# Filler matmuls of ones on TensorE at the change of layers and in the first three chunks of layer 1

## What was changed

A helper multiplies a 128x128 square of ones (bf16) with itself, repeated four times to 512 columns, into bank 3, n times; nobody reads the result. It is called 40 times over between the last matmuls of layer 0 and the first queries of layer 1, behind a wait for the last addition of layer 0's sums. After each of the eight query steps of chunk 0 it is called four times over, and after each of those of chunks 1 and 2 twice over: 40 + 32 + 16 + 16 = 104 matmuls in all.

```diff
+            def keep_busy(n):
+                for _ in range(n):
+                    mm(bank(3), ones_b[:, :], ones_b[:, :].unsqueeze(1).to_broadcast([P, 4, P]), start=True, stop=True,
+                       skip_group_check=True)
 
             def queries(c, u):
...
                 last.then_inc(S["qe_done"], 1)
+                if c < 3:
+                    keep_busy(4 if c == 0 else 2)
                 if u % 2:
                     roles_ahead(role_of, early_regs, G4 * c + k + 1)
...
+            pe.wait_ge(S["a_added"], 3 * C)
+            keep_busy(40)
 
             for c in range(-1, 5):
                 carry(c - 1)
```

## What the kernel has to compute

```python
h = jnp.maximum(_layernorm(x, axis=-1), 0.0)
support = h @ W
x = x + segment_sum(support[src] * edge_weight[:, None], dst) + b      # layer 0

h = jnp.maximum(_layernorm(x, axis=-1), 0.0)                            # layer 1
q, k, v = h @ Wq + bq, h @ Wk + bk, h @ Wv + bv
logits = jnp.sum(q[dst] * k[src], axis=-1) / np.sqrt(HD)                # per edge and head
alpha = softmax of logits over the edges of one dst
sa = (segment_sum(v[src] * alpha, dst) + h @ Wskip + bskip) @ Wo + bo
y = _layer_norm(h + sa, g1, be1)
x = x + _layer_norm(y + relu(y @ W1 + b1) @ W2 + b2, g2, be2)
```

## Baseline

| | |
|---|---|
| time, median of 3 | 1269.53 us |
| profiled execution | 1267.95 us, span 1266.1 us, mean granted clock 0.925 |
| TensorE matmul busy | 1056.9 us, 83% of the span |
| VectorE busy | 877.5 us, 69% |
| GpSimd busy | 856.6 us, 68% |
| layer 0's last matmuls of TensorE end | at about 586 us |
| layer 1's first matmul of TensorE | at 599.46 us |

### Its profile

One profiled execution on the slowest core, in us unless ns is written; L12 is line 12 of the kernel. 1 busy time (PEld: TensorE's weight loads), 2 busy tenths in 40 slices (PEclk: granted clock), 3 DMA queues, 4 the chain that ended last, 5 costly groups with the idle time before them and its releaser, 6 DMA issues. The chain is left out here.

```text
span 1266.1 us, 22175 instructions
## 1 busy us (share of the span) xinstructions
PE 1056.9 (83%) x5367; PEld 792.7 (63%) x5367; DVE 877.5 (69%) x2351; ACT 567.0 (45%) x1525; POOL 856.6 (68%) x885
## 2 busy tenths in 40 slices
PE   0259777787878778784688999999999999999997
PEld 0147444455545455452456788888888888888876
DVE  7727644445354444432889999999999999999962
ACT  3100111111111111112456877777777777777753
POOL 2477777777777777773777777677677777767600
PEclk9998988988878888888679999999999999999999
DMA  8383554545455454545877877878887887887600
GB/s 243 122 222 105 158 172 139 156 132 159 139 152 146 143 157 132 159 141 173 286 254 238 249 231 236 255 235 238 244 244 232 249 245 232 243 250 229 204 19 21
DMA packets 119134, 240.01 MB, mean 190 GB/s; under 512 B 22290, under 2 KB 69043, under 8 KB 119016
## 3 DMA queue, kind: packets, MB, share of 16 engines
q0 software_dynamic: 53504, 164.28, 44.5%
q1 hardware_dynamic: 65512, 74.31, 18.8%
HBM read 213.32 MB, written 25.19 MB: 188 GB/s over the span
## 5 line engine op out<-in xcount | busy, mean ns | idle before, releaser
L555 POOL DMA_INDIRECT gather_region<-kv_tab,src_e x416 | 433.2, 1041 | 181.0 <-issue 114.0
L525 POOL DMA_INDIRECT gather_region<-h_tab,src_e x416 | 398.3, 957 | 144.4 <-issue 89.3
L1633 PE MATMUL ps<-gather_region,wide_region 128*128 128x256 f32 x832 | 267.0, 468 | 94.5 <-DMA gather_region<-h_tab,src_e 91.5
L1633 PEld LDWEIGHTS ps<-gather_region,wide_region 128*128 128x128 f32 x832 | 182.2, 233 | 172.8 <-issue 147.4
L1846 PE MATMUL ps<-wide_region,slot_region 128*128 128x264 f32 x832 | 210.7, 400 | 3.4 <-ACT slot_region L669 1.3
L1771 PE MATMUL ps<-final_region,slot_region 128*128 x1248 | 174.1, 284 | 24.9 <-DMA final_region<-q_tab 13.4
L1846 PEld LDWEIGHTS ps<-wide_region,slot_region 128*128 128x128 f32 x832 | 152.9, 193 | 33.8 <-issue 9.5
L1771 PEld LDWEIGHTS ps<-final_region,slot_region 128*128 128x128 bf16 x1248 | 122.3, 100 | 63.1 <-issue 34.5
L1219 DVE TENSOR_TENSOR wide_region<-gather_region,ps 128x512 f32<-128x512 f32 x208 | 139.0, 676 | 21.5 <-PE ps L1771 13.1
L1226 DVE TENSOR_REDUCE logits<-wide_region 128x16 f32<-128x512 f32 x208 | 137.3, 670 | 1.0
L665 ACT ACTIVATE wide_region<-iota_j,loc_e 128x128 f32<-128x128 f32 x416 | 132.2, 396 | 0.0
(11 more groups left out here) (293 smaller groups left out, 1191.3 us busy)
## 6 DMA issues: line engine op xcount, KB each, us to landing
final_region<-q_tab SPq DMA_DIRECT2D x78, 192.0 KB, 4.1
final_region<-loc_lin SPq DMA_DIRECT2D x104, 128.0 KB, 5.2
gather_region<-h_tab,src_e POOLq DMA_INDIRECT x416, 2.8
gather_region<-kv_tab,src_e POOLq DMA_INDIRECT x416, 4.3
ux_tab<-slot_region SPq DMA_DIRECT2D x25, 256.0 KB, 2.8
slot_region<-ux_tab SPq DMA_DIRECT2D x25, 256.0 KB, 4.9
kv_tab<-slot_region SPq DMA_DIRECT2D x25, 224.0 KB
q_tab<-slot_region SPq DMA_DIRECT2D x25, 192.0 KB, 2.8
```

Source lines behind the costliest of these rows:

```text
L525: pool.indirect_dma_start(G0[:, par * CT + j, :], None, h0_tab, bass.IndirectOffsetOnAxis(src_e[:, t:t + 1], 0)).then_inc(landed[(par * CT ...
L555: pool.indirect_dma_start(KV[:, par * CT + j, :], None, kv_tab, bass.IndirectOffsetOnAxis(src_e[:, t:t + 1], 0)).then_inc(landed[(par * CT ...
L1633: mm(one(sums_a(par), r[t]), A0[:, par, j, :], G0[:, par * CT + j, :], start=False, stop=True, skip_group_check=True).then_inc(S["l0_mm"], 1)
```

## Forecast, written ahead of the run

Where the change acts, GpSimd's stream of gathers was taken to set the pace, not TensorE. The terms summed to 0 us on the end, give or take 1 us, giving 1269.3 us, range 1266.5 to 1272.0.

## Measured

Change in run time: +0.25%.

The kernel with the fillers took 1272.39 us, the median of 13 runs (1268.22 to 1275.53), beside 1268.86 us for the kernel before (13 runs, 1266.98 to 1271.77): ratio 1.0025, 95% interval 1.0014 to 1.0036. Run once more later on, the ratio was 1.0024 (1.0012 to 1.0036). So the change costs some 3 us.

The account below looks back on a forecast made before the run.

Parts of the forecast that it names:

- The step that failed: Layer 1's gathers: the change moves neither the start of GpSimd's stream (587.92 us) nor its pace.
- the term for another order of waits and another landing of gathers: At the end of the kernel: a changed order of waits and landing of gathers, 0 us, give or take 1 us.
- Its picture of the pace: Layer 1's gathers from 587.92 us: GpSimd issues one per 1.25 us without waiting for anybody.
- The step that held: Before 696.53 us: whatever TensorE loses or wins is swallowed by VectorE's last wait for gathered rows, 0.92 us.
- The forecast that it would stay up from 600 to 650 us: TensorE's clock in 600 to 650 us: probably full, saving some 10 us of matmul time, none on the path.
- The strongest way to the other side: Gathers' slack hides less; full clock from 651 to 661 us buys 3 us, 1266.5 us; chance 0.15 of over 0.2% faster.
- Sizes: Fillers on TensorE: 512 columns about 0.27 us at full clock, 0.49 us at half; the first 40 take 11 to 20 us.

## Afterwards

### Why the prediction was wrong, point by point

**The main cause.** The change costs 3 us (ratios 1.0025 and 1.0024 in two sets of runs) by the instructions that it adds to TensorE's stream, and not by their work. With all the fillers' work kept, their start put behind the last store of keys, and 24 one-column fillers added, the kernel took 1268.62 us, ratio 0.9999 (0.9987 to 1.0010), an interval that lies wholly below that of the change (1.0014 to 1.0036). And with 104 fillers of one column in the places of the wide ones the profiled execution took 683.4 us from the last store of keys to the end, beside 680.2 and 680.5 us before and 682.1 us twice with the change (its ratio, 1.0013 with 0.9999 to 1.0026, decides nothing by itself). Each filler is a weight load and a matmul (5471 of each on the page after, 5367 before). The profile shows blocks of instructions of 16 KB in queue 8, 56 of them (0.92 MB) after and 55 (0.90 MB) before. The 208 added instructions move the moments at which blocks are drawn: the 15th came at 606.81 us before, 18.9 us behind the first gather, and at 590.10 us after, 3.0 us ahead of it. At one of those moments, the last store of keys, the first gather is late in all five profiles with a block and in none of the six without; at a second a delay is argued, and how blocks elsewhere take part is open.

By the count of the traces a block holds 256 or 257 instructions of TensorE (14,343 in 56 packets after, 14,135 in 55 before). The 104 fillers with the 24 narrow ones are 256 instructions, about one block, and the block of chunk 4 was drawn at 102 us behind the first gather, beside 101 us before (105 us in a second profile). TensorE isn't held up by the block at 590.10 us, as the 40 fillers run from 590.01 us without a gap, 8.80 us for all; the first gather, 3.07 us behind the store in place of 2.03, is late beside it.

**First moment: the last store of keys.** Where TensorE runs into the fillers at the change of layers, a block is drawn while the last keys and values are stored, 0.1 to 0.5 us behind the issue of the last store, and layer 1's first gather comes 3.07 to 3.65 us behind that store (five profiles of four kernels); where none is drawn there, and the next comes 3.4 to 20.9 us behind the issue, it is 2.03 or 2.04 us (six profiles of five kernels). By an estimate from its share the packet of the block takes 1.2 us. In the two profiles each of the kernel before and of the change, this delay is 1.2 us on average of the 1.7 us by which the change is longer from the store to the end. (The interval of the ratio begins at 1.8 us, so the profiles show the low end of what the change costs.) With the fillers held until the store had landed, the kernel took 1270.63 us where the change took 1271.69 us beside it, 1.06 us less, though the intervals overlap. The delay need not reach the end: with the 40 fillers alone it was 3.65 us, and the ratio was 0.9997 (0.9985 to 1.0009), and from the first gather to the end its profile took 1.8 us less than before.

The block is a single packet, and beside it the last rows of the keys' stores land one by one, 0.6 us longer than before, while the 16 engines together are nearly idle (busy share 0.06 from 591.3 to 592.0 us). That they wait behind that packet is a guess; the traces don't show which engine carried what.

**Second moment: the rows for the seventh of the eight products of queries and keys in chunk 4** (the wait at 696.53 us before). With all 104 fillers in, a block is drawn 106 or 107 us behind the first gather, just when those rows are on their way (issued at 101 to 104 us, used at 109 to 111 us), and VectorE waits up to 2.58 us for them. With the blocks moved by 24 narrow fillers it didn't wait there at all, and the ratio went from 1.0015 (1.0004 to 1.0025) to 0.9999 (0.9987 to 1.0010). That this block is the reason is not shown. About half of the gain at this product, 1.3 of 2.7 us, came from gathers that were issued earlier. 104 one-column fillers behind the store, which put the block at 106 us too, brought back a wait of 1.04 us but a ratio of 1.0006 (0.9992 to 1.0020) and 679.4 us from the store to the end, less than before. And the kernel before starts this product 108.6 or 110.4 us behind the first gather, the change 109.1 or 110.6 us, a difference smaller than the scatter. What loses the last 0.15% stays open.

**The step that failed** is the sentence that the change moves neither the start nor the pace of the gathers. It looked at the fillers as work on TensorE alone. Seen as instructions to be fetched, they put a packet of 16 KB among those of the stores that the gathers wait for, and the start moved: the first gather came 3.07 and 3.44 us behind the last store of keys with the change, 2.03 and 2.04 us before. In the sum, the term for another order of waits and another landing of gathers was put at 0, give or take 1 us; the change costs some 3 us. The forecast was 1269.3 us, at most 1272.0; 1272.39 us was measured.

Its picture of the pace was too simple as well. One gather per 1.25 us holds for chunk 0 (16 gathers in 20.0 us), but the first 64 took 84.7 us before, 1.32 us each, and the stream did wait for VectorE in several profiles: 0.68 us once in the second profile of the kernel before, and 2.21 us at the start of chunk 4 in the change with its 40 fillers put behind the store.

**The step that held** is that the clock and TensorE's time in the first chunks don't set the end. The prediction said that TensorE's losses and gains before the last wait for rows, at 696.53 us, are swallowed by it. With the fillers in the chunks alone the ratio was 0.9991 (0.9978 to 1.0004). In the first profile after the change that wait ends 5.67 us later and the span is 6.0 us longer. The same reasoning should have led to the question of what else could delay the awaited transfers. But no delay of theirs goes to the end unchanged either: from this product to the end it was 567.8 to 570.4 us in the eleven profiles, a scatter nearly as wide as the effect.

**The clock.** The forecast that it would stay up from 600 to 650 us and that this would bring nothing was half right on the first and right on the second. The granted clock was 1.00 from 605 to 620 us, 0.66 from 620 to 630 us, where TensorE had waited for 3.89 us, 0.83 from 630 to 640 us and 1.00 from 640 to 660 us; before, it was 0.50 from 615 to 640 us. Fillers in the chunks alone, with the clock at 1.00 for most of 605 to 660 us, took 0.9991 (0.9978 to 1.0004) of the time before. Faster matmuls brought nothing while the gathers, one each 1.3 us, set the pace.

**The strongest way to the other side** was seen on the wrong side: a gain of 3 us by the full clock between 651 and 661 us. The clock was at 1.00 there with the change, and no gain came.

**Sizes.** A filler of 512 columns was put at 0.27 us at full clock; it took 0.22 us. The 40 were put at 11 to 20 us and took 8.80 us. Neither mattered.

**Not shown to be the change's.** The profile of the change is 4.1 us late ahead of its first filler. In eleven profiles of all kernels of this study, with the same TensorE instructions up to there, the last store of keys is issued anywhere between 585.88 and 590.04 us. Reading the two first traces side by side without that scatter would blame the change for 6 us, twice what it costs.

### What to carry to other kernels

Where the pace is set by a stream of transfers, don't ask only what added instructions cost on their engine; find the instruction queues in the DMA view, see when the added ones make a block be drawn, and compare that with the transfers that the path waits for. Filler work that held the clock brought nothing here, where the end hung on gathered rows; look for the last wait on data first. And for an effect of 0.2%, one trace of each kernel isn't enough to place it: take the distance between two neighbouring events, as from a store to what it releases, which repeated here within 0.01 us in six profiles, and not the time since the start. From the last store of keys to the end the change was 1.7 us longer in both pairs of profiles, give or take 0.2 us, where the whole spans differed by 6.0 and 1.8 us.

### What the runs showed of the hardware

A single block of instructions is a packet of 16 KB in queue 8 and takes some 1.2 us (an estimate from 3.7% of 16 engines over 2 us in the first profile after). Where one was drawn beside the last stores of keys and values, 125 rows in two stores of 224 and 26 KB, the gather that they release came 3.07 to 3.65 us behind the last issue, and 2.03 or 2.04 us where none was. Two parts of a change that cost nothing alone (0.9997 and 0.9991) gave a whole that costs 0.25%. They shift the stream by 80 and 128 instructions against 208, so blocks fall at other moments; that this is why they don't add up is the likeliest reading, and not shown.
